# Preparing stage of a two-layer deformable-convolution kernel: the sum of input, bias and filtered image moved from VectorE to GpSimd

### Which function is being tuned?

```python
gap = feat_l.mean(axis=(2, 3))                       # feat_l = _gn(x)
atten = jax.nn.sigmoid(gap @ w_atten.T)[:, :, None, None]
xg = feat_l * (1.0 + atten)
feat_arm = jnp.einsum('bchw,oc->bohw', xg, w_fsm)
cat = jnp.concatenate([feat_arm, feat_up * 2.0], axis=1)
off_feat = jnp.einsum('bchw,oc->bohw', cat, w_off)
...
return jax.nn.relu(out) + feat_arm                   # and x = x + this
```

### What was edited?

POOL takes over the sum and keeps storing it. At the start of an image POOL waits for the loaded input and writes `x + b_dcn` for the whole image into `x_arm` (one instruction of 128x4096). It then adds `arm` in eight strips as ACT delivers them, tells the loader that the input is used, and issues the stores as before. DVE's sum and its waits are gone. ACT now waits, ahead of writing a strip of `arm`, for POOL's add of the same strip of the image before. POOL's program runs image by image in order, so its first sum of an image stands behind the waits for all stores of the image before.

```diff
 @block.vector
-                    dve.wait_ge(x_arm_free, n + 1)
                     dve.wait_ge(off_free, n + 1)
                     for s in range(STRIPS + 1):
-                        if s < STRIPS:
-                            dve.wait_ge(arm_out, STRIPS * n + s + 1)
-                            px = slice(s * SPX, (s + 1) * SPX)
-                            ins = nc.vector.scalar_tensor_tensor(x_arm[:, px], arm[:, px], b_dcn[:], x_in[:, j, px], ALU.add, ALU.add)
-                            ins.then_inc(x_arm_out, 1)
...
-                    dve.wait_ge(x_arm_out, STRIPS * n + STRIPS)
-                    dve.sem_inc(x_used, 1)
 @block.scalar
                         act.wait_ge(arm_ps, STRIPS * n + s + 1)
+                        act.wait_ge(x_arm_out, STRIPS * n + s + 1)
 @block.gpsimd
-            with pool.Fori(0, B) as n:
-                pool.wait_ge(x_arm_out, STRIPS * n + STRIPS)
+            pool.sem_inc(x_arm_out, STRIPS)
+            pool.wait_ge(w_in, 112)
+
+            def image(i, n, j):
+                pool.wait_ge(x_ld[j], 32 * i + 32)
                 pool.sem_inc(spare, 1)
+                nc.gpsimd.tensor_scalar(x_arm[:], x_in[:, j], b_dcn[:], None, ALU.add).then_inc(x_b_s, 1)
+                pool.wait_ge(x_b_s, n + 1)
+                for s in range(STRIPS):
+                    px = slice(s * SPX, (s + 1) * SPX)
+                    pool.wait_ge(arm_out, STRIPS * n + s + 1)
+                    nc.gpsimd.tensor_tensor(x_arm[:, px], x_arm[:, px], arm[:, px], ALU.add).then_inc(x_arm_out, 1)
+                pool.wait_ge(x_arm_out, STRIPS * n + 2 * STRIPS)
+                pool.sem_inc(x_used, 1)
                 pool.dma_start(d["x_arm"][ds(n, 1)].rearrange("a c n -> (a c) n"), x_arm[:]).then_inc(x_arm_st, 16)
...
                 pool.wait_ge(x_arm_st, 16 * n + 16)
-                pool.sem_inc(x_arm_free, 1)
                 pool.wait_ge(off_st, 16 * n + 16)
                 pool.sem_inc(off_free, 1)
                 pool.wait_ge(fx_st, 128 * n + 128)
                 pool.sem_inc(fx_free, 1)
+
+            with pool.Fori(0, B // 2) as i:
+                for j in range(2):
+                    image(i, 2 * i + j, j)
```

More of the change, by code:

```diff
@@ L131, in phase_prepare @@
         fx_st = sem("a_fx_st")
-        x_arm_free = sem("a_x_arm_free")
+        x_b_s = sem("a_x_b_s")
         off_free = sem("a_off_free")
@@ L346, in _ @@
         def _(pool):
-            for free in (x_arm_free, off_free, fx_free):
+            for free in (off_free, fx_free):
                 pool.sem_inc(free, 1)
-            with pool.Fori(0, B) as n:
-                pool.wait_ge(x_arm_out, STRIPS * n + STRIPS)
+            pool.sem_inc(x_arm_out, STRIPS)
+            pool.wait_ge(w_in, 112)
+            def image(i, n, j):
+                pool.wait_ge(x_ld[j], 32 * i + 32)
                 pool.sem_inc(spare, 1)
+                nc.gpsimd.tensor_scalar(x_arm[:], x_in[:, j], b_dcn[:], None, ALU.add).then_inc(x_b_s, 1)
[6 more added lines that the diff above has]
+                pool.sem_inc(x_used, 1)
                 pool.dma_start(d["x_arm"][ds(n, 1)].rearrange("a c n -> (a c) n"), x_arm[:]).then_inc(x_arm_st, 16)
```

### What did one profiled run look like?

The page is one execution under the profiler, slowest core; times in us unless marked ns, Lnnn a source line. Parts: engine busy times, 40 slices in busy tenths (PEclk is TensorE's granted clock), DMA queues, the critical chain, the costliest instruction groups (busy, mean ns, idle before and its releaser), DMA issues. The chain is left out here.

```text
span 8109.1 us, 206173 instructions
## 1 busy us (share of the span) xinstructions
PE 6568.7 (81%) x64859; PEld 4511.5 (56%) x64859; DVE 6683.2 (82%) x14740; ACT 4960.9 (61%) x9659; POOL 5265.0 (65%) x6320
## 2 busy tenths in 40 slices
PE   6699979999999999999999957777777777777770
PEld 2488867777776767677777734443434343434340
DVE  7677779898898989898888858887878888878883
ACT  3222268898888889898888844444445444444441
POOL 1111157776777777777777747777777777777770
PEclk8899989998999999999989978888988888888885
DMA  5444468787888878887878858788778787878778
GB/s 211 165 120 120 120 165 195 185 200 175 191 192 185 193 180 200 185 199 184 189 185 187 193 148 262 241 255 248 245 241 261 241 253 245 255 247 250 237 217 334
DMA packets 736829, 1682.84 MB, mean 208 GB/s; under 512 B 83765, under 2 KB 156727, under 8 KB 724095
## 3 DMA queue, kind: packets, MB, share of 16 engines
q1 hardware_dynamic: 490383, 871.11, 43.3%
q0 software_dynamic: 208496, 731.38, 29.4%
q10 hardware_dynamic: 36864, 67.13, 2.3%
HBM read 1441.40 MB, written 227.90 MB: 206 GB/s over the span
## 5 line engine op out<-in xcount | busy, mean ns | idle before, releaser
L1795 POOL DMA_INDIRECT f_got<-columns,f_index x2304 | 2332.6, 1012 | 832.0 <-issue 736.2
L1880 DVE SCALAR_TENSOR_TENSOR f_samp<-f_got,f_wts,f_samp 128x128 f32<-128x128 f32 x6912 | 1960.2, 348 | 310.4 <-ACT f_samp L1656 235.6
L948 POOL TENSOR_TENSOR s_prodp<-s_prodp 128x384 f32<-128x384 f32 (+1 forms) x2048 | 1495.6, 730 | 695.6 <-DVE s_prodp L1197 441.3
L1025 PEld LDWEIGHTS s_ps_s<-s_fx,s_tent 64*128 64x128 f32 x24576 | 1586.7, 202 | 561.4 <-issue 317.6
L1025 PE MATMUL s_ps_s<-s_fx,s_tent 64*128 64x96 f32 x24576 | 1760.9, 293 | 131.3 <-ACT s_tent L1089 54.2
L1084 ACT ACTIVATE s_dist<-s_px,s_jcol 128x512 f32<-128x512 f32 x2304 | 1633.2, 709 | 36.8 <-issue 24.2
L1089 ACT ACTIVATE s_tent<-s_dist 128x512 f32<-128x512 f32 x2304 | 1429.1, 621 | 175.5 <-PE s_ps_s L1025 112.7
L1197 DVE TENSOR_TENSOR s_prod<-s_ps_s,s_roww 128x768 f32<-128x768 f32 x1280 | 1200.3, 949 | 200.7 <-PE s_ps_s L1025 169.8
L1210 DVE TENSOR_REDUCE s_samp<-s_prod 128x128 f32<-128x768 f32 x1280 | 1205.8, 943 | 0.0
L1197 DVE TENSOR_TENSOR s_prodp<-s_ps_s,s_roww 128x768 f32<-128x768 f32 x1024 | 972.6, 950 | 203.5 <-PE s_ps_s L1025 113.7
L1731 ACT ACTIVATE f_sampt<-f_ps_t 128x512 f32<-128x512 f32 x576 | 342.6, 595 | 1169.8 <-PE f_ps_t L1584 1147.5
(11 more groups left out here) (206 smaller groups left out, 7862.4 us busy)
## 6 DMA issues: line engine op xcount, KB each, us to landing
s_px<-px_pos SPq DMA_DIRECT2D x1152, 512.0 KB, 6.7
f_got<-columns,f_index POOLq DMA_INDIRECT x2304, 4.2
columns<-o_zeros POOLq DMA_DIRECT2D x64, 544.5 KB, 5.0
y<-f_y ACTq DMA_DIRECT2D x128, 256.0 KB, 4.1
columns<-f_turned SPq DMA_DIRECT2D x224, 128.0 KB
o_win<-off SPq DMA_DIRECT2D x66, 330.0 KB, 5.2
s_fx<-fx SPq DMA_DIRECT2D x128, 160.0 KB, 7.4
ym_pos<-o_ym POOLq DMA_DIRECT2D x65, 288.0 KB, 2.4
```

The lines of the kernel that those rows point to most:

```text
L948: nc.gpsimd.tensor_tensor(row(to, wide), row(to, wide), row(by, wide), ALU.add).then_inc(add_s, 1)
L1025: ins = nc.tensor.matmul(at(slice(0, C)), tent[own, l % TENTS, t * 128:(t + 1) * 128], fx[own, j, r0:r0 + count, g:g + CPG], start=True, s ...
L1795: pool.indirect_dma_start(got[:, g, t], None, table, bass.IndirectOffsetOnAxis(index[:, j, q:q + 1], 1)).then_inc(got_ld[g], 16)
L1880: ins = nc.vector.scalar_tensor_tensor(out, src, w, out, ALU.mult, ALU.add)
```

### How long did it take before?

| what | before |
|---|---|
| median of 3 runs | 8088.03 us (8087.59 to 8093.43) |
| the profiled execution, and its span | 8110.78 us, 8109.1 us |
| busy over the span: PE, DVE, ACT, POOL | 81%, 82%, 61%, 65% |
| DVE sum L241, 64 instructions of 128x512 | 47.0 us, 745 ns each |
| DVE add into `off` L255, 64 instructions | 44.0 us, 687 ns each |
| idle time of PE ahead of L302, ended by DVE's `off` | 39.8 us |
| idle time of POOL ahead of the store of `x_arm` L352, ended by DVE | 221.6 us |
| DVE busy in 108 to 145 us of the span | 31.78 of 37 us |
| L241, first and last start | 34.0 and 295.6 us |

### What did the forecast say?

POOL's chain of 37.5 us an image was to bound the preparing stage: six steps lose together about 15 us, the last wins 3, the first image 4, the last stores 2, so about +6 on 8088; predicted 8095 us, range 8070 to 8120.

### What happened to the run time?

Slower: a run takes 0.97% more time than it did.

The changed kernel takes 8167.56 us (median of 4 runs, 8156.42 to 8190.85) where the kernel before takes 8090.73: 1.0097 times as long, 95% interval 1.0075 to 1.0118.

The account below looks back on a forecast made before the run.

Parts of the forecast that it names:

- the ring: POOL, preparing stage: store landing, bias add, eight adds and 0.5 us hand-over, about 37.5 us an image against 34.7 before.
- the first image: Preparing stage: the first of the images was to win 4 us.
- the add of the bias: POOL, start of an image: 4096 elements, scaled from 915 ns for 864, about 4.2 us.
- the forecast +6: Whole kernel: losses and gains of the preparing stage summed to about +6 us, nearly nothing beside 8088.
- the burst of stores: POOL's stores, loads among them, drain in some 24 us; 1.5 us of issuing saved leaves 22.5 us an image.
- the last step: Preparing stage, last image-to-image step: no load beside its stores, so it wins about 3 us.
- the adds: POOL, each image: eight adds of 512 elements at about 1.28 us each, 10.3 us.
- a way to a slower end: POOL's adds slowed by DVE beside them: 40 us an image, kernel 8112 us; slower end given 0.28.
- would give back about 4 us an image: DVE, preparing stage: losing eight sums of 0.745 us, 6.0 us an image, alone returns about 4, PE's strips then closer.

### Why was the prediction wrong?

The prediction said +6 us (8095, 8070 to 8120); measured were 8167.56, against 8090.73 before. The main cause is the pass that adds the bias column on POOL, 128x4096 elements in 10.6 us an image: with that pass left out the preparing stage ends at 349.3 us of the span instead of 428.1, where it ended at 332.5 before the change, and the kernel takes 8102.86 us, no longer than before within its interval. It costs in two ways that replace each other. In the changed kernel it stands in a closed chain on POOL (stores landed, pass, eight adds, stores; the ring, below), which sets the pace. And it holds DVE up when an instruction that it can hold stands beside it: with a pass of the same form beside the old kernel, whose result nothing uses, the kernel took 8168.57 us against 8103.64, because one sum of DVE waited out most of each pass.

- That the change makes a ring on POOL, through the landing of its own stores, was right. The store of x_arm comes every 48.4 us after and came every 35.3 before; seven steps of 13.1 us and 4.3 us at the first image are the 95.6 us of the stage. With DVE's held scaling moved out of the way the ring still took 45.2 us and the kernel 8171.84 us.
- The step that failed is the size of a term: "the add of the bias, 4096 elements: by 915 ns for 864, about 4.2 us" (in proportion it would be 4.3). Measured were 10.6. The row it was scaled from has two constants as operands, the pass has a column of one value per partition. With constants in its place the same pass took 3.6 us, the ring 41.5 us and the kernel 8130.34 us. These 6.4 us in seven steps are 45 of the 90 us by which the stage's 95.6 exceed the forecast +6. Worked out the same way, the longer adds are 12 of the rest, the first image 8, and the burst of stores with the last step most of what is left. The Trainium skill, page "GPSIMD Engine Reference", section "Engine selection", calls one-input work on GpSimd "roughly line-rate": the traces agree for constants, 0.88 ns per element, and not for the column, 2.59 ns.
- The other two terms of the ring were too small as well: the adds 12.1 us instead of 10.3 (each 1.26 us when DVE's widening is out of the way, up to 2.29 beside it), and the burst of stores 24.3 to 26.0 us while loads share it, instead of 22.5. That DVE slows POOL's adds had been named as a way to a slower end and priced at a ring of 40 us; it came true, but makes only 1.8 of the 10.9 us by which the ring of 48.4 exceeds the forecast 37.5.
- Two gains at the ends of the stage did not come. The last step, without loads, was to win 3 us; it took 44.2 us from pass to pass, 9 more than an image before. The first image was to win 4 us; its store of x_arm comes 4.3 us later, at 54.20 instead of 49.91.
- That DVE without its sums "would give back about 4 us an image" did not come true even without the pass. With no pass and with POOL's waits for landings moved behind other work, DVE had 47 us of sums less, and the stage was still 9.7 us longer than before. DVE's widening instructions of 128x1024 (they stretch the small image to full width) took 1.5 to 2.3 us on average instead of 1.22, beside POOL's adds; 32.7 of the 47.0 us went there, and the adds themselves grew to 1.82 us. What would be gained if the two did not meet was not measured.
- The prediction knew DVE and POOL beside each other only as "POOL's adds are slowed by DVE", priced at 8112 us. It did not have that POOL stops DVE. In the changed kernel a scaling of 0.69 us took 9.8 us (median of 8). It was mostly hidden there, as `fx` was ready within about 1 us of when POOL came to it: with the scaling and widening moved out of the way, 19.5 of the stage's 95.6 us came back. Once POOL's waits were moved so that the pass no longer stood behind the last landing, the hold fell on DVE's chain of 128x1 columns (0.16 us became 10.57 to 11.59 in seven of eight images), and the time stayed at 8173.22 us. So while the pass is there, shortening the ring by its waits alone gives nothing.
- The Trainium skill, page "SBUF — State Buffer", section "Who interferes with whom", says that a VectorE instruction with two SBUF inputs, or one such as `tensor_scalar` in a 2-port mode, and a GpSimd instruction that reads SBUF exclude each other for a whole instruction. The traces agree where a pass ran beside the old kernel: the sum with two SBUF inputs took 9.19 us beside it, while DVE's adds of `ps_off` (PSUM) and `up`, which have one, stayed at 0.69 us (677 to 694 ns in all 64). In which mode the scaling with its one input ran, no run here shows.

What stays open: the whole kernel is 76.8 us slower where the stage is 95.6 us longer. In the profiled execution before, the gathering stage, a later one that the change does not touch, took 3079.8 us; in the one after and in those of the six variants it took 3053.5 to 3064.2. That execution before lies 20 us above its kernel's median, so this may be chance; one trace of before can't tell.

### What carries over to other kernels?

Price an instruction on POOL from a row with the same kinds of operands: a constant and a column of values differed threefold. Before work is moved to POOL to relieve DVE, ask which of DVE's instructions will stand beside it; here a sum, a scaling, a copy and even a 128x1 instruction waited some 8 to 12 us for POOL's pass, however little they had to do, while the adds with one input in PSUM did not. And where an engine that waits for landed stores gets work of its own, add up its whole turn (stores, landing, new work) and compare it with the pace before.

### What did the runs show that was not expected?

- A hold can begin before POOL's record of the instruction does. In the run with the waits moved, DVE's 128x1 instruction was held from 164.60 to 175.18 while the pass is recorded from 166.26 to 176.88: the same 10.6 us, 1.7 earlier, at a time when POOL's record still shows it issuing stores. The ends differ too: this instruction ended 1.7 us ahead of the recorded end of the pass, the sum of 9.19 us beside the old kernel 1.2 us ahead of it, and the scaling in the changed kernel 0.6 us behind it. Why was not tried.
- Moving DVE's scaling and widening forward by some 18 us, with no less work, shortened the adds on POOL from 12.08 to 9.80 us an image: both sides lose when they meet.
- In some images of the changed kernel POOL's issue of a piece of `fx` stood still for 2.5 to 5.5 us with no wait that the profile shows (3.96 us ahead of 161.56). The wait for landing behind it was shorter by about as much, 13.0 us there and 16.6 to 17.6 in three images without it, and first store to next pass took 25.5 us there and 24.3 to 26.0 in those three. So it seems to have lengthened nothing.
